# An attention and feed-forward layer on eight cores: the hand-written order of the feed-forward stretch is replaced by a list scheduler

### What is the reference?

```python
xn = layernorm(x)                        # x: 16 x 2048 x 1024, float32
q, k, v = xn @ wq.T, xn @ wk.T, xn @ wv.T          # 16 heads of 64
q, k = softplus(q), softplus(k)          # magnitudes, turned by cos/sin of position (and a bias for k): 128 wide
attn = softmax(q_embed @ k_embed.T / 8) @ v @ wo.T

def coupling_net(h):                     # 1024 -> 1024 -> 512 -> 256 -> 1, gelu between, sigmoid at the end
    ...
def twist(x):                            # o_r, o_i, p_r, p_i = four quarters
    return concatenate([p_r, -p_i, -o_r, o_i])
gf = global_net(mean(xn, axis=sequence))
out = xn
for _ in range(3):                       # three cycles, one after the other
    combined = 0.7 * gf + 0.3 * coupling_net(out)
    out = out + (0.1 + adaptive_range * (combined - 0.5) * 2) * twist(out)
return x + attn + out
```

### Which lines change?

The hand-written order of the feed-forward stretch goes. `feed_forward(s)` gives a class `Plan` every stage with an engine, a duration, a rank, the stages it comes after (with latencies) and the PSUM bank or buffer it needs; `Plan.run()` simulates five engines and repeatedly takes the stage that can start first, the lower rank winning a tie. For that the parts of a stage on different engines become stages of their own (`ue`, `vve`, `f2e`, `mixg`, `fin1a`, `fin1d`, `lnte` ...), the first `f2` block of a cycle is cut in three parts, and `wo` has the highest rank number. x and y get a third buffer each (in the room of `nw1`, so only after the last `vv`). In sequence 0's stretch the plan also holds sequence 1's norm, all 8 `qk` units, 4 `v` units and 4 `rope`s of its first pair; 4 `v` and 2 `qk` units of these were fillers in sequence 1's attention before. The coefficient tiles `cf` get a set for each of the four chunks.

```diff
+PA, PD, AP, AD, DA, DP = 0.3, 0.27, 0.25, 0.23, 0.25, 0.25
+F2_PARTS = [[(0, 4), (4, 6), (6, 8)], [(0, 8)], [(0, 8)], [(0, 8)]]
+class Plan:
+    def __init__(self, o):
+        self.o, self.todo = o, {}
+    def task(self, st, engine, took, rank, after, bank=None, frees=None, back=0.25, opens=(), at_least=0.0):
+        self.todo[st] = (engine, took, rank, after, bank, frees, back, opens, at_least, len(self.todo))
+    def run(self):
+        clock = {"PE": 0.0, "ACT": 0.5, "DVE": 0.5, "SP": 0.0, "Pool": 0.0}
+        end, bank_of = {}, {}
+        bank_free = {"pv0": 1.2, "pv1": 0.5, "s0": 0.5, "s1": 0.5, "x2": 1e9, "y2": 1e9}
+        todo = dict(self.todo)
+        while todo:
+            best = None
+            for engine, now in clock.items():
+                pick = None
+                for st, (e, took, rank, after, banks, frees, back, opens, at_least, n) in todo.items():
+                    if e != engine or any(d in todo for d, _ in after):
+                        continue
+                    t = max([now, at_least] + [end[d] + lat for d, lat in after if d in end])
+                    if banks:
+                        t = max(t, min(bank_free.get(b, 0.0) for b in banks))
+                    if t > 1e8:
+                        continue
+                    rate = (t, rank, n)
+                    if pick is None or rate < pick[0]:
+                        pick = (rate, st, t)
+                if pick and (best is None or pick[2] < best[2]):
+                    best = pick
+            _, st, t = best
+            engine, took, rank, after, banks, frees, back, opens, at_least, n = todo.pop(st)
+            bank = None
+            if banks:
+                bank = bank_of[st] = min(banks, key=lambda b: bank_free.get(b, 0.0))
+                bank_free[bank] = 1e9
+            self.o.add(*st, bank=bank)
+            end[st] = clock[engine] = t + took
+            if frees:
+                bank_free[bank_of[frees]] = end[st] + back
+            for bank in opens:
+                bank_free[bank] = end[st] + 0.3
 def order_of_work():
...
+        o.add("lnte", s, tb)
+    def feed_forward(s):
+        plan = Plan(o)
+        T = plan.task
+        four = ("w0", "pv0", "w1", "pv1")
+        DMA_IN, DMA_OUT, DMA_W = 4.4, 3.7, 9.5
+        last = s == BATCH - 1
+        X, Y = ("x0", "x1", "x2"), ("y0", "y1", "y2")
+        T(("otr", s, NP - 1, 1), "PE", 0.45, 1, [], bank=("w0", "w1"), at_least=1.2)
+        T(("oev", s, NP - 1, 1), "DVE", 0.61, 0, [(("otr", s, NP - 1, 1), PD)], frees=("otr", s, NP - 1, 1))
+        T(("gca", s), "ACT", 0.8, 1, [(("ue", s, 0, 3), 0.0)])
+        T(("gc2", s), "PE", 0.5, 0, [(("gca", s), AP)], bank=four)
+        T(("gcb", s), "ACT", 0.4, 0, [(("gc2", s), PA)], frees=("gc2", s))
+        T(("gc3", s), "PE", 0.15, 0, [(("gcb", s), AP)], bank=four)
+        T(("gcc", s), "ACT", 0.2, 0, [(("gc3", s), PA)], frees=("gc3", s))
+        T(("gcd", s), "DVE", 0.5, 0, [(("gcc", s), AD)])
+        for q in range(NCH):
+            for ob in range(CK):
+                old = [(("f2", s, q - 2, 2, 3, 0), 0.0), (("mixg", s, q - 2, 2, ob // 2), 0.0)] if q >= 2 else []
+                T(("u", s, q, ob), "PE", 1.73, 2 + 2 * q, old, bank=four)
+                T(("ue", s, q, ob), "ACT", 1.04, 1, [(("u", s, q, ob), PA)], frees=("u", s, q, ob))
+                old = [(("mix", s, q - 2, 2, ob // 2), 0.0)] if q >= 2 else []
+                T(("vv", s, q, ob), "PE", 1.73, 3 + 2 * q, old, bank=four, opens=("x2", "y2") if (q, ob) == (NCH - 1, CK - 1) else ())
+                T(("vve", s, q, ob), "DVE", 0.6, 1, [(("vv", s, q, ob), PD)], frees=("vv", s, q, ob))
+            for it in range(3):
+                for ob in range(4):
+                    for part, (lo, hi) in enumerate(F2_PARTS[ob]):
+                        need = [(("ue", s, q, hi - 1), AP)] if it == 0 else [(("mixg", s, q, it, (hi - 1) // 2), AP)]
+                        if it == 0 and q:
+                            need.append((("f4t", s, q - 1, 2), 0.0))
+                        if part:
+                            need.append((("f2", s, q, it, ob, part - 1), 0.0))
+                        T(("f2", s, q, it, ob, part), "PE", 0.216 * (hi - lo), 0, need, bank=None if part else four)
+                    T(("f2e", s, q, it, ob), "ACT", 0.57, 0, [(("f2", s, q, it, ob, len(F2_PARTS[ob]) - 1), PA)], frees=("f2", s, q, it, ob, 0))
+                for ob in range(2):
+                    T(("f3", s, q, it, ob), "PE", 0.87, 0, [(("f2e", s, q, it, 3), AP)], bank=four)
+                    T(("f3e", s, q, it, ob), "ACT", 0.57, 0, [(("f3", s, q, it, ob), PA)], frees=("f3", s, q, it, ob))
+                if it < 2:
+                    T(("f4b", s, q, it), "PE", 0.43, 0, [(("f3e", s, q, it, 1), AP)], bank=four)
+                    T(("f4be", s, q, it), "ACT", 0.6, 0, [(("f4b", s, q, it), PA)], frees=("f4b", s, q, it))
+                    T(("cbd", s, q, it), "DVE", 1.2 if it else 0.47, 0, [(("f4be", s, q, it), AD), (("gcd", s), 0.0)])
+                T(("f4t", s, q, it), "PE", 0.35, 0 if it == 2 else 1, [(("f3e", s, q, it, 1), AP)] + ([(("f4b", s, q, it), 0.0)] if it < 2 else []), bank=four)
+                T(("f4te", s, q, it), "ACT", 0.2, 0, [(("f4t", s, q, it), PA)], frees=("f4t", s, q, it))
+                T(("ctd", s, q, it), "DVE", 2.2 if it == 2 else 0.1, 0, [(("f4te", s, q, it), AD), (("gcd", s), 0.0)])
+                if it < 2:
+                    for g in range(4):
+                        need = [(("cbd", s, q, it), 0.05), (("ue", s, q, 2 * g + 1), AD)]
+                        need += [(("vve", s, q, 2 * g + 1), 0.05)]
+                        if it == 0 and g >= 2:
+                            need.append((("mixg", s, q, 1, g - 2), AD))
+                        T(("mix", s, q, it + 1, g), "DVE", 2.0 if it else 1.4, 0, need)
+                        T(("mixg", s, q, it + 1, g), "ACT", 1.22, 0, [(("mix", s, q, it + 1, g), DA)])
+            for tb in range(4 * q, 4 * q + 4):
+                wait = [(("f4t", s, q, 2), 0.0)] if tb % 4 >= 2 else []
+                if tb == 0:
+                    wait.append((("oev", s, NP - 1, 1), 0.3))
+                else:
+                    wait.append((("wo", s, tb - 1, 1), 0.0))
+                T(("wo", s, tb, 0), "PE", 1.73, 20, wait, bank=(f"s{tb % 2}",))
+                T(("wo", s, tb, 1), "PE", 1.73, 19, [(("wo", s, tb, 0), 0.0)])
+                T(("ldx", s, tb), "SP", 0.06, 0, [(("ldx", s, tb - 1), 0.0)] if tb else [], bank=X)
+                T(("fin1a", s, tb), "ACT", 1.7, 2, [(("ctd", s, q, 2), DA), (("ldx", s, tb), DMA_IN)] + ([(("fin1a", s, tb - 1), 0.0)] if tb else []), bank=Y)
+                T(("fin1d", s, tb), "DVE", 1.6, 2, [(("fin1a", s, tb), AD)], frees=("ldx", s, tb))
+                T(("fin2", s, tb), "DVE", 1.2, 1, [(("fin1d", s, tb), 0.0), (("wo", s, tb, 1), PD)], frees=("wo", s, tb, 0))
+                T(("store", s, tb), "SP", 0.06, 0, [(("fin2", s, tb), 0.2)], frees=("fin1a", s, tb), back=DMA_OUT)
+        if not last:
+            for tb in range(TB):
+                if tb:
+                    T(("ldu", tb, 1), "SP", 0.06, 0, [(("lnorm", 1, tb - 1), 0.2)], bank=("u0",))
+                else:
+                    T(("ldu", tb, 1), "SP", 0.06, 0, [], bank=("u0",))
+                T(("lnorm", 1, tb), "DVE", 0.73, 2, [(("ldu", tb, 1), DMA_IN)] + ([(("lntr", 1, tb - 2), PD)] if tb >= 2 else []), frees=("ldu", tb, 1))
+                q = tb // 4
+                T(("lntr", 1, tb), "PE", 0.45, 1, [(("lnorm", 1, tb), DP), (("u", s, q, CK - 1), 0.0), (("vv", s, q, CK - 1), 0.0)], bank=four)
+                T(("lnte", 1, tb), "ACT", 0.9, 2, [(("lntr", 1, tb), PA)], frees=("lntr", 1, tb))
+            T(("ld_early",), "SP", 0.06, 0, [(("mixg", s, 2, 2, 3), 0.2)])
+            for r in range(4):
+                need = [(("ld_early",), 5.0), (("mixg", s, 2, 2, 3), AD)]
+                if r:
+                    need.append((("ktab", 1, 0, r - 1), 0.0))
+                T(("ktab", 1, 0, r), "DVE", 0.67 if r < 2 else 2.25, 4, need)
+            for j in range(2):
+                T(("ld_wqk", 1, j), "Pool", 1.0, 0, [(("vv", s, NCH - 1, CK - 1), 0.3)])
+            T(("vones", 1), "Pool", 0.5, 0, [(("f2", s, NCH - 2, 2, 3, 0), 0.3)])
+            end = ("f4te", s, NCH - 1, 2)
+            halves = []
+            for n, (w, ch) in enumerate(((1, 0), (1, 1), (0, 0), (0, 1), (1, 2), (1, 3), (0, 2), (0, 3))):
+                for c in range(CK):
+                    key = ("qk", 1, 0, w, ch, c)
+                    need = [(("qk", 1, 0, w, ch, c - 1), 0.0)] if c else [(("ld_wqk", 1, 0), DMA_W), (end, 0.0)]
+                    if not c:
+                        need += [(("lnte", 1, tb), AP) for tb in range(4 * ch, 4 * ch + 4)]
+                    T(key, "PE", 0.216, 9 if c == 0 else 8, need, bank=None if c else four)
+                T(("qexp", 1, 0, w, ch), "ACT", 0.48, 1, [(("qk", 1, 0, w, ch, CK - 1), PA), (end, 0.0)], frees=("qk", 1, 0, w, ch, 0))
```

(185 more changed lines are left out.)

81 lines of the change are left out of this document (38 added, 43 removed).

### What did one profiled run look like?

How to read it: one execution, slowest core, us unless ns; L and a number is a source line. 1 busy time by engine, 2 the same in 40 slices (tenths; PEclk the granted TensorE clock), 3 DMA queues, 4 the chain that set the end, 5 groups by cost and what they waited for, 6 DMA issues and landing times.

```text
span 1806.1 us, 45705 instructions; the slowest of 8 cores (1795.8 to 1806.1 us)
## 1 busy us (share of the span) xinstructions
PE 1659.5 (92%) x16388; PEld 967.3 (54%) x16692; DVE 790.7 (44%) x1410; ACT 1455.2 (81%) x2111; POOL 14.9 (1%) x34
## 2 busy tenths in 40 slices
PE   4899999999998999999789999999999899899985
PEld 2566666666665544444346666666666554344432
DVE  7535455464431044445654345345334112444463
ACT  5799999999999656555559999999999985565542
POOL 0000000000000000000000000000000000000000
PEclk9899999999999999999899999999999999999998
DMA  8301121211009001323531110110100620012113
GB/s 251 51 2 20 19 52 39 43 47 44 2 15 187 1 24 48 101 86 106 140 106 19 20 20 3 19 20 2 20 2 2 140 49 1 2 46 71 70 59 105
DMA packets 21526, 92.78 MB, mean 51 GB/s; under 512 B 2624, under 2 KB 2880, under 8 KB 20288
## 3 DMA queue, kind: packets, MB, share of 16 engines
q1 hardware_dynamic: 17568, 66.12, 11.1%
q0 software_dynamic: 3744, 23.73, 8.2%
HBM read 96.78 MB, written 16.78 MB: 63 GB/s over the span
## 4 chain that ended last, share of the span: by engine, by line
PE 74%; ACT 9%; DVE 8%; issue 7%; DMA 2%; DVEq 0%; ACTq 0%; SPq 0%
PE ring L723 22%; PE ps_pv L744 13%; PE ps_w L707 11%; PE ps_w L693 5%; PE ps_w L818 4%; PE ps_w L803 4%; ACT pt L933 4%; PE ring L860 2%; PE ring L818 2%; PE ring L803 2%; PE ps_pv L803 2%; PE ps_pv L818 2%; PE ps_w L830 1%; PE ps_w L769 1%; PE ps_w L758 1%
## 5 line engine op out<-in xcount | busy, mean ns | idle before, releaser
L933 ACT ACTIVATE pt<-ring 128x1024 bf16<-128x1024 f32 (+1 forms) x1228 | 1017.5, 1046 | 7.3 <-PE ps_pv L744 5.7
L723 PE MATMUL ring<-qe,ke 128*128 128x512 bf16 x1884 | 570.1, 378 | 31.6 <-ACT pt L933 16.8
L744 PEld LDWEIGHTS ps_pv<-V,pt 128*128 128x128 bf16 x8192 | 375.9, 97 | 211.8 <-issue 24.8
L744 PE MATMUL ps_pv<-V,pt 128*128 128x65 bf16 x8192 | 415.7, 193 | 8.1 <-ACT pt L933 4.0
L707 PE MATMUL ps_w<-xn,wqk 128*128 128x512 bf16 x942 | 291.7, 382 | 7.2 <-ACT etmp L914 2.6
L723 PEld LDWEIGHTS ring<-qe,ke 128*128 128x128 bf16 x2048 | 170.4, 98 | 150.5 <-issue 95.8
L1114 DVE RECIPROCAL rec<-ps_pv 128x4 f32<-128x4 f32 x128 | 23.2, 181 | 327.7 <-PE ps_pv L744 327.0
L693 PE MATMUL ps_w<-wqk,xn 128*128 128x128 bf16 x2048 | 156.6, 220 | 0.3
L860 PE MATMUL ring<-woT,ai 128*128 128x512 bf16 x505 | 121.0, 390 | 17.2 <-DVE yt L1271 16.6
L693 PEld LDWEIGHTS ps_w<-wqk,xn 128*128 128x128 bf16 x2048 | 122.3, 98 | 8.6 <-issue 0.7
L974 ACT ACTIVATE h<-ps_w,sm 128x512 bf16<-128x512 f32 x70 | 48.1, 687 | 82.8 <-PE ps_w L818 47.9
(11 more groups left out here) (184 smaller groups left out, 1669.3 us busy)
## 6 DMA issues: line engine op xcount, KB each, us to landing
ut<-x SPq DMA_DIRECT2D x32, 512.0 KB, 4.2
xt<-x SPq DMA_DIRECT2D x32, 512.0 KB, 3.9
out<-yt SPq DMA_DIRECT2D x32, 512.0 KB, 3.5
wqk<-wqk POOLq DMA_DIRECT2D x16, 768.0 KB, 8.8
lx<-x SPq DMA_DIRECT2D x16, 512.0 KB, 8.7
w1t<-cnw POOLq DMA_DIRECT2D x2, 2048.0 KB, 20.2
woT<-wo POOLq DMA_DIRECT2D x2, 2048.0 KB, 43.8
gw<-gcw SPq DMA_DIRECT2D x2, 2048.0 KB, 21.8
```

Of the source, the lines that this page charges most:

```text
L723: mm = pe.matmul(ring[:, h % RB * 512:(h % RB + 1) * 512], ke[j % 2][hh][:, blk * 128:(blk + 1) * 128], qe[j % 2][hh][:, qc * 512:(qc + 1) ...
L744: mm = pe.matmul(ps_pv[0][:, t * (D + 1):(t + 1) * (D + 1)], pt[OP_OF[h] % NT][:, c0:c0 + 128], V[j % 2][:, at_v:at_v + D + 1], start=(blk ...
L933: act.activation(pt[e % NT][:, 0:n * 512], src, AF.Exp, bias=-8.0, scale=0.125).then_inc(sem["exp_done"], 1)
```

### What were the times without the change?

| | before |
|---|---|
| median of 3 executions | 1806.18 us (1805.93 to 1807.31) |
| profiled execution, its own time | 1807.67 us |
| span of its slowest core (core 2) | 1806.1 us |
| spans of the other cores | 1795.8 to 1805.2 us |
| busy on core 2: TensorE, ScalarE, VectorE | 1659.5, 1455.2, 790.7 us |
| mean granted TensorE clock, core 2 | 0.982 |
| feed-forward matmuls of sequence 0 start at | 605.7 us |
| first score matmul of sequence 1 | 936.8 us |
| feed-forward matmuls of sequence 1 start at | 1479.8 us |
| x and output transfers: issue to landing, median | 3.9 and 3.5 us for 512 KB |

### Did it help?

Change in run time: -2.6%.

| | before | after |
|---|---|---|
| median of the executions | 1806.66 us | 1760.53 us |
| ratio after / before, 95% interval | | 0.9739 (0.9720 to 0.9758) |
| span of the profiled execution, slowest core | 1806.1 us (core 2) | 1755.8 us (core 5) |
| busy TensorE, ScalarE, VectorE | 1659.5, 1455.2, 790.7 us | 1670.6, 1454.1, 789.6 us |
| mean granted TensorE clock of that core | 0.982 | 0.990 |

What follows compares the result with a forecast made beforehand. Behind attention, TensorE was taken to bound the kernel where order is good, the chain of cycles and output buffers where fillers run out. 18 + 5 + 19.5 - 10.4 + 5 + 4 - 7 = 34 us won: 1773 us, range 1760 to 1793.

Steps and rivals of the forecast that it cites:

- finer order: Sequence 1's feed-forward stretch up to 1742 us: of TensorE's 14 us idle time the finer order wins 5.
- TensorE's idle time is all there is to win: Behind attention: no matmul is removed, so TensorE's idle times in both sequences' stretches are all that can be won.
- The last chunk lacks filler: Sequence 1 after 1742 us: `wo` kept for last fills chunk 3's chain; of 26 us idle, 18 us won.
- In sequence 0, 19.5 of 27.5 us are won: Sequence 0's feed-forward stretch: of 27.5 us of TensorE idle time some 8 stay and 19.5 are won.
- Six units moved: Two `qk` and four `v` units moved ahead of attention cost 10.4 us; attention gives back an estimated 5.
- The held-back projections crowd the y buffers: Leftover `wo`: a round over three y buffers takes 3.8 us against 3.46 of matmuls; 7 us lost over both sequences.
- Fewer idle spells give back some clock: Granted TensorE clock, 0.87 and 0.82 in the two bad stretches: fewer idle spells win an estimated 4 us.

### Why was the forecast right in its main mechanism and wrong in its size?

The main cause of the 47 us is that TensorE's idle time goes away because the output projection is held back for the last chunk *and* the list scheduler's order lets it run there. With only these two (two buffers, no moved projections) the kernel took 1766.8 us against 1806.2, 39 of the 47 us. Neither does it alone: the scheduler with the output projection as first filler, two buffers and unmoved projections took 1799.0 us (7 us won), and the hand-written order with the projection held back in sequence 1, in the one placement that was run, took 1814.3 us (8 us lost). In the full change the rank of the output projection alone is worth 30 us: 1789.0 against 1759.0 us. The third buffer is worth about 5 us (1764.1 us without it) in the full change, and 10.5 us where the projections stay in attention (1766.8 against 1756.3 us); moving six projection units ahead of attention brings nothing that can be seen (1756.3 us without it, intervals overlapping).

Two steps of the forecast failed. The gain of the finer order ahead of the last chunk was put at 5 us, with no row behind the figure, and measured 12.0 us. The y buffers were expected to hold the projection up for 7 us, and did not.

Point by point:

- *TensorE's idle time is all there is to win.* Right. Its idle time in sequence 1's feed-forward stretch fell from 41.5 to 11.7 us, and the stretch became 32.9 us shorter. The rest is the clock, below.
- *The last chunk lacks filler; of the 26 us at the end some 8 stay, 18 are won.* Right: behind the last `vv` matmul the idle time fell from 26.9 to 9.8 us, 17.1 won. With the projection as first filler one mix was bare for 8.5 us and TensorE waited 8.4 us at the end.
- *The finer order wins 5 of the other 14 us of sequence 1.* This is the term that was mis-sized most. From the first `u` to the last `vv` matmul TensorE stood idle for 13.8 us and stands idle for 1.8: 12.0 us won. With the list scheduler it was 1.5 to 3.0 us in every variant. Before, the idle time there was in waits of 1.4 us or less, nearly all for a ScalarE result between two links of the chain, and in the new order other work stands at those places. The window that the forecast read also began 28 us late.
- *In sequence 0, 19.5 of 27.5 us are won.* Too high: between the borders of the table the idle time fell from 28.1 to 13.1 us, so 15. Of what stays, 5.7 us are one wait of `f2`, up to 847.9 us.
- *Six units moved cost 10.4 us and attention gives back 5.* It gave back 7.5 (543.0 to 535.5 us); with the units put back attention took 544 us and its start came 7.9 us earlier, so the move pays for itself and no more. That 5 was 2.5 us too low.
- *The held-back projections crowd the y buffers, 7 us lost.* Wrong, and the second term of the miss. I took one store of 6.14 us for the rule, though the median of the kernel before was 3.5 us; after the change it is 2.8 us. With 3.5 us a round over three buffers is 2.8 us, less than the 3.46 us of a block's matmuls, and there is no loss. The sum was off as well: 5 and 6.14 us over three buffers are 3.7 us and not 3.8, so 5 us in place of 7. The last 128 matmuls of the projection in sequence 0 ran in 27.71 us, 3.46 us for each block, with no wait at all. With two buffers instead of three the first scores of sequence 1 waited 7.3 us for an add, against 1.6 us.
- *Fewer idle spells give back some clock, 4 us.* The direction holds: between 860 and 900 us the granted clock rose from 0.87 to 1.00 (a shorter dip, 0.91, now lies between 820 and 860) and the mean of the span from 0.982 to 0.990. TensorE's busy time in sequence 1's stretch fell from 285.6 to 281.8 us for the same work, and in sequence 0's it rose by 6.3 us where the moved units cost 10.4. That makes 3.8 and 4.1 us, together about twice the 4 of the forecast. This is rough, as the clock was not changed by itself and some matmul records are missing from the traces.

The sum for sequence 1 was 21.5 us (18 + 5, half of the 4, less half of the 7) against 32.9 measured. The difference, 11.4 us, is most of the 16.2 us by which the 50.3 us between the spans exceed the sum of 34.1: 7.0 of finer order, 3.5 of a crowd that did not come and 1.8 of clock, less 0.9 in the last part. For sequence 0 and the attention behind it the sum was 12.6 us against 16.2: 3.5 of the crowd, 2.5 of attention and 2.1 of clock more, 4.5 of idle time less.

One more thing the runs show: a better order ahead of the last chunk is worth less if the fillers are gone when the chunk comes. With the list scheduler and no work held back, sequence 1 had 11.1 us less idle time up to the last `vv` matmul and 5.7 us more behind it. The forecast had booked the two terms as independent, and they are not.

What stays open: the scheduler was not run with the hand-written order's own share of 16 early halves of the projection (as first filler it placed 20), so the 7 us of the scheduler alone may be somewhat low. Holding back by hand was tried with one placement and in sequence 1 only; it put none of the eight moved halves into the last mix, where the idle time is, and four of them where they made the chain longer. So it is not shown that no hand-written placement would do. How the 39 us would divide with other placements is not settled, nor why the third buffer is worth 5 us beside the moved projections and 10.5 without them. Nor was the cut of the first `f2` block into three parts taken away by itself, or the four sets of coefficient tiles; both are counted with the scheduler.

### What carries over to other kernels?

Where one engine's work is a chain plus independent fillers, count the fillers that the last chain will have: work that nothing waits for should be spent last, as an early idle time that is cured with it comes back in part at the end (5.7 of 11.1 us here). Then look at the wait just ahead of the filler itself: if it waits for a buffer that another engine frees behind other work, as the projection did here for 6.8 and 8.9 us in the kernel before, that engine's order has to change too. Gains of such parts need not add: here the scheduler alone won 7 us, holding back by hand as it was placed lost 8 us, and the two together won 39 us.

### What did the runs show of the hardware?

After 8.4 us of idle time the last 32 matmuls of the output projection took 9.37 us in the kernel with the projection as first filler, where 32 of the same form take 7.07 us in an unbroken stream. The granted clock was 0.50, the lower of its two levels, in their first 3.6 us and 1.00 from 1781 us on. An idle spell at the end is thus paid again in the matmuls behind it. By the Trainium skill, "TensorE: Matmul & The Clock Gate", section "What's actually happening", the engine's default is the lower clock, 1.2 GHz, and activity releases it to 2.4 GHz; the trace agrees, with 634 ns for the longest of these matmuls of 128x512 against a median of 379.

At full clock the pace was not disturbed by the transfers: the 128 matmuls from 897.65 us on kept 216.5 ns each (27.71 us / 128) while the core moved 201 GB/s (900 to 927 us). The Trainium skill, "TensorE: Matmul & The Clock Gate", section "Wait — 56ns, not 53.3ns?", gives 215.7 ns from start to start for 512 columns at 2.4 GHz; the trace agrees within 0.4%, with all eight cores at work.
